# Second attention's maxima sent in two halves by batch, and expert and router weights laid out by the host

**Trace summary.** How to read it: one execution, slowest core, us unless ns; L and a number is a source line. 1 busy time by engine, 2 the same in 40 slices (tenths; PEclk the granted TensorE clock), 3 DMA queues, 4 the chain that set the end, 5 groups by cost and what they waited for, 6 DMA issues and landing times.

```text
span 1003.0 us, 18438 instructions
## 1 busy us (share of the span) xinstructions
PE 899.5 (90%) x6039; PEld 659.4 (66%) x6039; DVE 732.9 (73%) x1280; ACT 428.0 (43%) x703; POOL 401.2 (40%) x542
## 2 busy tenths in 40 slices
PE   4699999999886869999999999999998677788998
PEld 3355555565444658888888888888886455556775
DVE  6778787878884555899679967997677656676654
ACT  5166665656446223232323233333452233446553
POOL 7755454546125013323233333232486545644000
PEclk9599999999977879999999999999999889999999
DMA  6322222222102156323232323213444546530011
GB/s 188 102 91 74 89 75 85 79 82 85 52 2 66 31 119 159 111 62 108 65 104 63 106 67 106 64 63 103 147 110 126 112 104 149 114 81 3 1 42 42
DMA packets 70872, 86.04 MB, mean 86 GB/s; under 512 B 19690, under 2 KB 54794, under 8 KB 67738
## 3 DMA queue, kind: packets, MB, share of 16 engines
q1 hardware_dynamic: 66922, 82.76, 30.3%
q10 hardware_dynamic: 3888, 2.49, 0.9%
HBM read 68.60 MB, written 16.02 MB: 84 GB/s over the span
## 4 chain that ended last, share of the span: by engine, by line
PE 70%; DVE 10%; DMA 9%; POOL 5%; issue 3%; ACT 1%; SPq 1%; DVEq 0%; ACTq 0%; POOLq 0%
PE psum L1897 12%; PE psum L1899 12%; PE psum L1898 12%; PE psum L1830 6%; PE psum L2210 4%; PE psum L1816 4%; DMA Qst<-max_rows 4%; DVE row_max L1274 3%; PE psum L1788 3%; DMA Qg<-rows_m 3%; PE psum L2053 2%; PE psum L2182 2%; PE psum L2056 2%; PE psum L1803 2%; PE psum L1910 1%
## 5 line engine op out<-in xcount | busy, mean ns | idle before, releaser
L808 POOL TENSOR_TENSOR hid_lo<-hid,hid_hi 128x512 fp32r<-128x512 f32 x96 | 127.8, 1332 | 288.0 <-ACT hid_hi L1068 287.9
L1274 DVE TENSOR_REDUCE row_max<-psum 128x2 f32<-128x512 f32 x256 | 159.7, 683 | 25.4 <-PE psum L1788 24.9
L1897 PE MATMUL psum<-XT_hi,wgu_hi 128*128 128x512 f32 x384 | 154.9, 403 | 0.1
L1899 PE MATMUL psum<-XT_hi,wgu_lo 128*128 128x512 f32 x384 | 150.8, 393 | 0.0
L1898 PE MATMUL psum<-XT_lo,wgu_hi 128*128 128x512 f32 x384 | 150.4, 392 | 0.0
L999 ACT ACTIVATE probs<-psum 128x1024 f32<-128x1024 f32 x128 | 124.3, 1022 | 56.0 <-PE psum L1816 55.9
L1108 ACT ACTIVATE silu_g<-psum 128x512 f32<-128x512 f32 x96 | 57.5, 599 | 167.8 <-PE psum L1899 165.5
L1420 DVE TENSOR_TENSOR gated<-psum,silu_g 128x512 f32<-128x512 f32 x96 | 66.1, 689 | 79.0 <-PE psum L1899 58.4
L1788 PE MATMUL psum<-Kst,Qst 96*128 96x256 bf16 x512 | 93.3, 286 | 13.7 <-DMA Kst<-st_scratch 8.0
L1816 PE MATMUL psum<-Qst,Kst 128*128 128x256 bf16 x512 | 80.2, 282 | 14.4 <-DMA Qst<-max_rows 14.1
L1428 DVE TENSOR_TENSOR hid<-gated,share 128x512 f32<-128x512 f32 x96 | 80.3, 837 | 4.6 <-DMA share<-comb_scratch 4.6
(11 more groups left out here) (292 smaller groups left out, 1720.5 us busy)
## 6 DMA issues: line engine op xcount, KB each, us to landing
share<-comb_scratch SPq DMA_DIRECT2D x64, 192.0 KB, 3.0
share<-comb_scratch SPq DMA_DIRECT2D x64, 128.0 KB, 3.1
st_scratch<-parts SPq DMA_DIRECT2D x16, 384.0 KB, 2.7
share<-comb_scratch SPq DMA_DIRECT2D x64, 64.0 KB, 2.6
Qst<-st_scratch SPq DMA_DIRECT2D x16, 192.0 KB
Kst<-st_scratch SPq DMA_DIRECT2D x16, 192.0 KB
raw_gu<-_L_ffn_gate_up_proj_dram SPq DMA_DIRECT2D x32, 96.0 KB, 2.1
raw_d<-in_L_ffn_down_proj_dram SPq DMA_DIRECT2D x16, 192.0 KB, 2.9
```

The source lines that it names most:

```text
L808: nc.gpsimd.tensor_tensor(hid_lo[:, rs % 3, :], hid[:, rs % 2, :], hid_hi[:, rs % 3, :].bitcast(FP32), ALU.subtract).then_inc(hid_lo_done, 1)
L1274: nc.vector.tensor_reduce(row_max[:, h, :], front_bank(n + h).rearrange("p (t m) -> p t m", t=2), AX.X, ALU.max).then_inc(front_used, 1)
L1897: mm(out_ap, w_hi_ap, m_hi, start=first, stop=False)
L1899: return mm(out_ap, w_lo_ap, m_hi, start=False, stop=final)
```

**Timings so far.**

| stretch of the span, us | PE busy us | DVE busy us | ACT busy us | POOL busy us | granted clock |
|---|---|---|---|---|---|
| 280 to 300 | 16.42 | 17.18 | 10.77 | 6.33 | 0.84 |
| 300 to 320 | 14.09 | 8.96 | 13.23 | 8.15 | 0.76 |
| 320 to 340 | 13.32 | 8.45 | 5.79 | 6.74 | 0.80 |
| 480 to 520 | 40.00 | 25.22 | 11.98 | 12.93 | 1.00 |
| 720 to 760 | 40.00 | 31.94 | 17.62 | 33.63 | 1.00 |
| 780 to 820 | 29.65 | 23.18 | 14.01 | 20.70 | 0.83 |
| 820 to 860 | 30.46 | 26.28 | 15.52 | 20.09 | 0.96 |
| 860 to 900 | 32.19 | 27.15 | 17.40 | 21.78 | 0.96 |

**Computes.**

```python
x = x + tanh(g_xattn[0]) * L0_xattn(layernorm(x), ctx, ctx, ...)   # 16 heads
x = x + tanh(g_ffn[0])   * L0_ffn(layernorm(x), gate_w, gate_up, down)
x = x + tanh(g_xattn[1]) * L1_xattn(layernorm(x), ctx, ctx)
x = x + tanh(g_ffn[1])   * L1_ffn(layernorm(x), w1, w2, w3)        # NF4 round trip

# L0_ffn: 32 experts, top 8, kept up to a cumulative share of 0.8
combine = ...                       # [tokens, 32], from softmax(x @ gate_weight.T)
for w_gu, w_d, ce in experts:       # w_gu [192, 256], w_d [256, 96]
    g, u = split(x @ w_gu.T)
    acc += (silu(g) * u) @ w_d.T * ce[:, None]

# L1_xattn: 16 heads of 16, 128 queries and keys in each batch
scores = where(key <= query, q @ k.T / 4, -10000.0)
out = softmax(scores) @ v
```

**Patch.**

1. The host lays `gate_up`, `down` and the router's `gate_weight` out already turned. Each period's weights come in two transfers of whole partitions; ScalarE and VectorE read the high and low parts from these tiles in SBUF, and TensorE's transposes of the weights and their semaphores are gone. The router's weights are loaded early.
2. The maxima of a group go in two halves, one for each batch: GpSimd's split, the transpose (m0, m1), the copy and the DMA exist twice, and a batch's scores wait only for their own half. The turn strings are reordered, and the maxima's tiles are laid out by batch and moved so that they share no memory with what the experts use.
3. The copies of the value tiles go from GpSimd to ScalarE, and the exponential of the masked weights is done for each batch. Some GpSimd work changes its order. The load of the last stage's weights moves from turn 1 to turn 5, and their transposes to turns 6 and 7.

```diff
-        TURN_LEAD = "d0 r0 r1 e d1 r2 r3 d2 r4 r5 r6 r7 d3 m b2 t2".split()
-        TURN_0 = "s0 r0 r1 s1 r2 r3 q v0 b3 t3 r4 r5 s2 r6 r7 v1 l b4 m t4 s3 v2 o v3".split()
-        TURN_1 = "s0 q r0 r1 l- r2 r3 s1 r4 r5 v0 r6 r7 s2 v1 o- l b m t s3 v2 o v3".split()
...
+        TURN_LEAD = "d0 r0 r1 e d1 r2 r3 d2 r4 r5 r6 m0 r7 d3 b2 m1 t2".split()
+        TURN_0 = "s0 r0 r1 s1 v0 r2 r3 q v1 s2 b3 m0 t3 r4 r5 s3 l r6 r7 v2 o b4 m1 t4 v3".split()
+        TURN_1 = "s0 q s1 r0 r1 v0 l- r2 r3 v1 o- s2 m0 r4 r5 s3 l r6 r7 v2 b o m1 t v3".split()
+        TURN_4 = "s0 q s1 r0 r1 v0 l- r2 r3 v1 o- s2 m0 r4 r5 s3 l r6 r7 v2 o m1 v3".split()
+        TURN_6 = "s0 s1 r0 r1 v0 l- r2 r3 v1 o- s2 m0 r4 r5 s3 l w0 r6 r7 v2 w3 o m1 w1 v3".split()
...
@@ SyncE's queue
-                for c, rows, e, i in SEGMENTS:
-                    for k in range(2):
-                        sp.dma_start(raw_gu[rows[0]:rows[1], slot, k, c, :],
-                                     gate_up_rows(gate_up, p, e, k * INTER + i, rows[1] - rows[0])).then_inc(raw_loaded, 16)
-                for k in range(2):
-                    sp.dma_start(raw_d[:, slot, k, :].rearrange("o (e i) -> o e i", e=4),
-                                 down_cols(down, p)[128 * k:128 * k + 128]).then_inc(raw_loaded, 16)
+                sp.dma_start(raw_gu[:, slot].rearrange("p c r -> p (c r)"), gate_up[p]).then_inc(raw_loaded, 16)
+                sp.dma_start(raw_d[:, slot].rearrange("p c r -> p (c r)"), down[p]).then_inc(raw_loaded, 16)
...
+            def send_maxima(g, b):
+
+                sp.wait_ge(g_used, ring_number(g, ("max", b)) + 1)
+                sp.dma_start(Qg[(g + 1) % 3][MAXROW:MAXROW + 3, :, b, :], rows_m[:, b, :]).then_inc(gmax_rows[b], 16)
@@ GpSimd
+            def split_maxima(g, b):
+
+                n = g + 1
+                half = 2 * n + b
+                if n >= 1:
+                    pool.wait_ge(masked_in, half - 1)
+                    pool.wait_ge(gmax_split, half - 1)
+                    pool.wait_ge(g_ready, ring_number(g - 1, ("max", b)) + 1)
+                if n >= 3:
+                    pool.wait_ge(g_used, out_unit(PER_GROUP * (n - 3) + b) + 1)
+                pool.wait_ge(g_used, ring_number(g, ("row", b, 3)) + 1)
+                chain(nc.gpsimd.tensor_scalar(neg_g[:, b], maxg[:, b], floor[:, 0:1], -1.0, ALU.max, ALU.mult))
+                nc.gpsimd.tensor_scalar(masked_p[:, n % 3, b], neg_g[:, b], MASKED * 4.0, 0.0, ALU.add, ALU.min).then_inc(masked_in, 1)
+                chain(nc.gpsimd.tensor_copy(parts_m[:, b, 0], neg_g[:, b]))
+                chain(nc.gpsimd.tensor_tensor(res_m[:, b], neg_g[:, b], parts_m[:, b, 0], ALU.subtract))
+                chain(nc.gpsimd.tensor_copy(parts_m[:, b, 1], res_m[:, b]))
+                nc.gpsimd.tensor_tensor(parts_m[:, b, 2], res_m[:, b], parts_m[:, b, 1], ALU.subtract).then_inc(gmax_split, 1)
@@ ScalarE, high parts of the weights
-                act.wait_ge(w_psum, n + 1)
+                if k == 0:
+                    act.wait_ge(raw_loaded, p * RAW_COUNT + RAW_COUNT)
                 c = k // 2
...
+                hi, raw = ((wgu_hi, raw_gu), (wd_hi, raw_d))[k % 2]
+                nc.scalar.copy(hi[:, slot, c].rearrange("p k r -> p (k r)"), raw[:, slot, c]).then_inc(w_hi, 1)
...
+            def value_tile(n):
+
+                act.wait_ge(c1_loaded[n // 4], 16)
+                if n >= 2:
+                    act.wait_ge(g_pv, 2 * n - 2)
+                nc.scalar.copy(Vg[:, n % 2, :, 0:L1_HD], C1[:, n, :].rearrange("p (h d) -> p h d", d=L1_HD)).then_inc(v_ready, 1)
+
+            def masked_weight(n):
+
+                act.wait_ge(masked_in, n + 1)
+                at = masked_p[:, n // PER_GROUP % 3, n % PER_GROUP]
+                nc.scalar.activation(at, at, ACT.Exp, scale=0.25).then_inc(masked_ready, 1)
@@ TensorE, experts
-            def write_weights(p, slot, k, n, rn):
-
-                if k == 0:
-                    pe.wait_ge(raw_loaded, p * RAW_COUNT + RAW_COUNT)
-                if rn >= 1:
-                    pe.wait_ge(w_lo, n)
-                c = k // 2
-                if k % 2 == 0:
-                    for m in range(4):
-                        last = nc.tensor.transpose(psum[:, 5, 128 * m:128 * m + 128],
-                                                   raw_gu[:, slot, m // 2, c, 128 * (m % 2):128 * (m % 2) + 128], ident[:])
-                else:
-                    for m in range(2):
-                        last = nc.tensor.transpose(psum[:, 5, 128 * m:128 * m + 128],
-                                                   raw_d[:, slot, m, 128 * c:128 * c + 128], ident[:])
-                last.then_inc(w_psum, 1)
@@ TensorE, second attention
                     elif u[0] == "scores":
                         b, half = divmod(u[1], 2)
                         k = 4 * g + u[1]
-                        pe.wait_ge(gmax_rows, 16 * (g + 1))
+                        pe.wait_ge(gmax_rows[b], 16 * (g + 1))
@@ host
+    v = inputs["L0_ffn_gate_up_proj"].reshape(PERIODS, 4, 2, INTER, D).transpose(0, 2, 1, 3, 4).reshape(PERIODS, 2, TILES, 128, 2, 128)
+    inputs["L0_ffn_gate_up_proj"] = v.transpose(0, 5, 2, 1, 4, 3).reshape(PERIODS, 128, TILES * 4 * 128)
```

More of the change, by code:

```diff
@@ L114, in program @@
         zero = sb("zero", [128, 1])
+        gate_T = sb("gate_T", [128, 2, EXPERTS])
         veps = sb("veps", [128, B])
@@ L230, in program @@
         share = tmp("share", [128, STEPS, BLK])
-        raw_gu = tmp("raw_gu", [128, 2, 2, TILES, D])
-        raw_d = tmp("raw_d", [128, 2, 2, TILES * 128])
+        raw_gu = tmp("raw_gu", [128, 2, TILES, 4 * 128])
+        raw_d = tmp("raw_d", [128, 2, TILES, 2 * 128])
         wgu_hi = tmp("wgu_hi", [128, 2, TILES, 4, 128], FP32R)
@@ L259, in program @@
         XF_lo = late_sb("XF_lo", [128, 2, 2, BLK], FP32R)
-        out_g = late_sb("out_g", [128, 2, 512], FP32)
+        maxg = late_sb("maxg", [128, PER_GROUP, L1_HEADS], FP32)
         num_g = late_sb("num_g", [128, 2, L1_HEADS, L1_HD], FP32)
@@ L265, in program @@
         rden_g = late_sb("rden_g", [128, 2, L1_HEADS], FP32)
-        maxg = late_sb("maxg", [128, L1_HEADS, PER_GROUP], FP32)
+        neg_g = late_sb("neg_g", [128, PER_GROUP, L1_HEADS], FP32)
+        res_m = late_sb("res_m", [128, PER_GROUP, L1_HEADS], FP32)
+        parts_m = late_sb("parts_m", [128, PER_GROUP, 3, L1_HEADS], BF16)
+        rows_m = late_sb("rows_m", [3 * L1_HEADS, PER_GROUP, 128], BF16)
+        masked_p = late_sb("masked_p", [128, 3, PER_GROUP, L1_HEADS], FP32)
+        between = late_sb("between", [128, 416], FP32)
         C1 = late_sb("C1", [128, B, D], FP32)
+        out_g = late_sb("out_g", [128, 2, 512], FP32)
         phase = ctx.enter_context(ExitStack())
@@ L314, in program @@
         comb_stored = [sem(f"comb_stored{i}") for i in range(BLOCKS)]
-        w_psum = sem("w_psum"); w_hi = sem("w_hi"); w_lo = sem("w_lo")
+        w_hi = sem("w_hi"); w_lo = sem("w_lo")
         gate_ready = sem("gate_ready"); up_ready = sem("up_ready");
@@ L325, in program @@
         kq_step = sem("kq_step"); kq_split = sem("kq_split"); kq_stored = sem("kq_stored"); kg_ones = sem("kg_ones")
-        g_stack = [sem(f"g_stack{i}") for i in range(3)]; gmax_step = sem("gmax_step"); gmax_split = sem("gmax_split"); gmax_rows = sem("gmax_rows")
+        g_stack = [sem(f"g_stack{i}") for i in range(3)]; gmax_step = sem("gmax_step"); gmax_split = sem("gmax_split"); gmax_rows = [sem(f"gmax_rows{i}") for i in range(PER_GROUP)]
         masked_ready = sem("masked_ready"); c1_hi_done = sem("c1_hi_done"); c1_lo_done = sem("c1_lo_done")
@@ L401, in turn1 @@
                 k = int(u[1:]) if u[1:].isdigit() else None
-                seq.append({"s": ("scores", k), "v": ("values", k), "r": rows[k] if u[0] == "r" else None, "q": ("q", g + 2), "m": ("max",),
+                seq.append({"s": ("scores", k), "v": ("values", k), "r": rows[k] if u[0] == "r" else None, "q": ("q", g + 2), "m": ("max", k),
                             "b": ("back", g + 4 if k is None else k), "t": ("statistics", g + 4 if k is None else k), "w": ("weights", k), "x": ("features", k), "d": ("down", k), "e": ("early",),
@@ L485, in _ @@
             sp.dma_start(tanh_g[:, 2:4], v_bcast(g_ffn, 128)).then_inc(w_late, 16)
+            sp.dma_start(gate_T[:], gate_w).then_inc(gate_loaded, 16)
             for i, w in enumerate((w1, w2, w3)):
@@ L595, in _ @@
                     if p + 1 == PERIODS and i == 8:
-                        sp.wait_ge(w_psum, 6 * PERIODS)
+                        sp.wait_ge(w_lo, 6 * PERIODS)
                         for k in range(4):
@@ L633, in _ @@
             store_unit(GROUPS + 1)
-            read_stack(1, Qg, g_scratch, 0, GROUPS + 1)
+            def send_maxima(g, b):
+                sp.wait_ge(g_used, ring_number(g, ("max", b)) + 1)
+                sp.dma_start(Qg[(g + 1) % 3][MAXROW:MAXROW + 3, :, b, :], rows_m[:, b, :]).then_inc(gmax_rows[b], 16)
             for g in TURNS1:
                 n = g + 2
```

(111 more changed lines are left out.)

32 lines of the change are left out of this document (7 added, 25 removed).

**Forecast.** TensorE was taken to set the time between about 360 and 765 us, never resting at the full granted clock. Gains of 15.3 + 4 + 13.5 = 32.8 us led from 1006.2 to about 973 us, range 959 to 987.

**After the run.** Slower: a run takes 0.96% more time than it did.

The changed kernel took 1014.73 us (median of 4 runs, 1014.41 to 1016.31) against 1005.38 us of the kernel before beside it: the ratio is 1.0096, 95% interval 1.0076 to 1.0115. It is slower by 1%, where a gain of 33 us had been forecast. The span of the profiled execution went from 1003.0 to 1014.6 us.

A forecast was written before the change was run, and what follows sets the result against it.

The forecast's parts named there:

- the experts' steady periods: Between about 360 and 765 us: removing TensorE's weight transposes saves 2.19 us in each of seven periods, 15.3 us.
- the second attention: Stage after the experts: sending the maxima in two halves shortens TensorE's waits, 13.5 us gained after deductions.
- The entry of the experts: Before the steady periods: the first period's six tile transposes and the router's turn go, partly hidden behind routing; 4 us gained.
- eight hand-overs: Second attention: the next group's scores wait 2.07 us each for the late write of the maxima; 16.5 us saved.
- 4 us more than the 6.6 of before: Second attention: of the gain, 4 us come back as maxima transposes waiting for GpSimd, which already cost 6.6 us.
- an earlier first hand-over out of the experts: Passing from the experts into the second attention: this hand-over starts earlier, estimated at 2 us more gained.
- The rival: New turn order: in-order queues stall, TensorE at each maxima transpose for GpSimd; 48 us, ending near 1021 us; slower 0.03.

**Why the prediction was wrong.**

The forecast was 973 us, 33 us faster; measured were 1014.7 us, 1.0096 of the kernel before. It failed in two terms, each for its own reason: the experts' steady periods, 15.3 us forecast and none gained, and the second attention, 13.5 us forecast as gained and 18.8 us lost. The second is what made the kernel slower.

- **The experts' steady periods: 15.3 us, since "VectorE and ScalarE keep their copies, only read from another place, and both have slack".** This step failed. The 15.3 us of TensorE's transposes in seven periods were real, as the 14.3 us gained below show, but the steady periods took 400.0 us before and after. VectorE's low parts of the weights had read PSUM and SBUF and now read SBUF twice, and `wd_lo` went from 0.42 to 0.88 us on average, `wgu_lo` from 0.68 to 1.12, up to 1.51 and 1.77 us when GpSimd works on `hid_lo`, its low part of the hidden values. VectorE was busy 313 of 400 us before and 332 after, and TensorE, now faster, waited for its `acc` and `wd_lo`, 10.4 us in all. With the raw tile copied to PSUM by ScalarE and subtracted from there, 0.68 us inside a `hid_lo` of 1.84 us, the steady periods took 385.7 us: 14.3 us gained, and the kernel 1002.5 us. The Trainium skill, SBUF — State Buffer, Who interferes with whom, states that a VectorE instruction "with two SBUF inputs contends with a GpSimd instruction that reads SBUF", and that with at most one it does not, outside the two-port modes. The traces agree on both counts, with these durations. The slack was read as an average and the duration as a property of the shape; it is one of the operands' places and of the neighbour too.
- **The entry of the experts: 4 us.** The right way and too small. The first `acc` came 7.1 us earlier, and with the weights' part alone 10.3 us.
- **The second attention: 13.5 us gained.** This is the main cause of the slower kernel: the stage took 18.8 us longer (164.9 against 146.1). The wait for the DMA of the maxima did go; it was 13.2 us in this stage, where the forecast had counted eight hand-overs for 16.5. But TensorE works its queue in order, and the transposes of the maxima (m0 and m1) now stood right behind other units with no slack for GpSimd: TensorE waited 25.4 us there, where the forecast had 4 us more than the 6.6 of before. The forecast looked at m1 alone; the larger waits, about 2.7 us in most turns and up to 4.8, were at m0, since GpSimd's low values and rstd work stand ahead of the first split in its own queue. The forecast also gave 2 us to an earlier first hand-over out of the experts; its wait of 2.9 us went, but TensorE now waits 4.3 us more for the queries' own transfer (`Qg<-g_scratch`) at the start of the turns, as in every kernel with the new turn strings (3.6 to 4.3 us). With m0 and m1 moved later in the turn strings alone the stage took 147.3 us and the kernel 997.0; with GpSimd's first split ahead of that work alone, 151.8 and 1000.0 us.
- **The clock was left out.** Of the 18.8 us only 8.4 are more idle time; 10.4 are the same matmuls at a granted clock of 0.87 instead of 0.93. After a 2.77 us wait a matmul of 512 columns took 0.61 us where one took 0.38 ahead of it, and the granted clock of the next 4 us was 0.50, the lower of the two levels (1.2 and 2.4 GHz). Both edits that shortened the waits brought the clock of the stage to 0.92.
- **Half the maxima is not half the chain.** GpSimd's six instructions that split the maxima took 1.92 us for both batches and take 1.73 us for one, 128x16 instead of 128x32. So splitting bought an earlier start at the price of a second chain of nearly the full length, 16 in place of 8. Even with m0 and m1 moved the second attention gained nothing over the kernel before: the wait for the transfer was back at 10.4 us beside 9.9 us for GpSimd, 20.3 in place of 19.8. The forecast's gain had turned from one wait into another. Of that kernel's stage the part up to turn 6 was 3.6 us shorter than before and the last two turns 4.8 us longer.
- **The rival** named in the forecast, TensorE stalling at each transpose of the maxima for GpSimd, was the right mechanism for the second attention. Its size was 25 us of waits, not 48, and the forecast gave slower a chance of 0.03. It says nothing of the steady periods, whose loss came from elsewhere.

With the low parts read from PSUM and the transposes of the maxima moved later, in one kernel, it took 990.7 us, the steady periods 386.7 and the second attention 146.5 us: two separate losses. The weights' part alone, 995.7 us, was worth having. That the halves of the maxima are worth anything is not shown: no kernel measured here has a shorter second attention than the 146.1 us before, and none has the halves without the other changes of that stage. Open are some 5 us in the last two turns, which no run traced to the moved weight transposes or to ScalarE's new work, and the entry's 3 us between kernels with the same code there.

**What to carry to other kernels.**

When an operand moves from PSUM to SBUF, cost the instruction anew with what GpSimd does beside it; its old duration in the trace holds only for the old place, and an average of idle time does not show the slack where it is needed. Before a unit is moved forward in an in-order queue, follow its producer's queue back, and count the other work that stands ahead of it there: slack on the consumer's side, in the units between the producer's last input and the wait, is what hides a chain. Splitting the work of a chain of tiny dependent instructions gives two chains of nearly the old length rather than two halves, and TensorE's idle time is to be priced with the lower clock that follows.

**What was not expected of the hardware.**

- A VectorE subtraction of 128x256, 0.41 us alone, took 1.51 us when GpSimd's two-input instruction ran beside it, ending 0.28 us after it. The same of 128x512 with one input in PSUM took 0.68 us inside it.
- GpSimd's `hid_lo` rose too, from 1.33 to 1.47 us on average in the steady periods, and VectorE's `q_value` addition, whose inputs both lie in SBUF, from 1.21 to 1.31 us. Which of the two is held up follows from which began first. In all three kernels looked at (before, changed, and with the low parts from PSUM) every such `q_value` that began ahead of a `hid_lo` took 1.21 us, and the `hid_lo` begun inside it up to 1.93. In the changed kernel alone six `q_value` began after a `hid_lo`, and these took 1.96 to 1.97 us. With the low parts from PSUM `q_value` is back at 1.21 and `hid_lo` at 1.40 us.
- Only 8.4 us more idle time in a stage of 146 us went with 10.4 us more busy time for as many matmuls, at a granted clock of 0.87 instead of 0.93.
